# Reordering the first tiles of a decoder layer's feed-forward stage on TensorE

### What does this kernel compute?

```python
# part 1, w_gate and w_up (1376, 512), w_down (512, 1376)
s = silu(x @ w_gate.T)
s = s with the 688 entries of least |s| in each row set to 0
x = layernorm(x + (s * (x @ w_up.T)) @ w_down.T)
# part 2: cross attention with ctx (16 heads), residual, layernorm
# part 3: dense layer plus LoRA experts (top 2 of 8), residual, layernorm
```

### What does the change do?

On TensorE: the first third of tile 0's gate product goes between the first and the second weight panel, each of its four steps waiting for one unit of the first panel; the panels behind it alternate with parts of the products; x of tile 1 is turned, and the interference blocks are made, behind the second part of tile 0's up product. The fourth x is turned and the gate product of tile 2 made before the first down product, and the up product of tile 2 behind it; from tile 3 on the order is as before. The transposed product of tile 0 takes banks 3 to 5, and the units of the last up and last down panel take other banks. The last down panel's units are turned one by one within the first down product. ScalarE runs a one-column Silu before all else, takes the silu of tile 0 before the second x, and makes all four counts of tiles 1 and 2 before it evacuates the transposed product. VectorE splits the third x before it picks the first threshold, and runs the count part of tile 1's search before it splits the transposed product of tile 0.

```diff
--- before.py
+++ after.py
@@ -243,7 +243,7 @@
 
         def turned_bank(t, g):
 
-            return ps[:, g, :]
+            return ps[:, g if t else 3 + g, :]
 
         score_ps = [ps[:, 0, :], ps[:, 1, :]]
         ptr_ps = [ps[:, 2, :], ps[:, 3, :]]
@@ -362,6 +362,7 @@
         GATE_UP = range(0, unit_end[5])
         GATE, UP = range(0, unit_end[2]), range(unit_end[2], unit_end[5])
         DOWN = range(unit_end[5], unit_end[8])
+        UP_LAST = range(unit_end[4], unit_end[5])
         DOWN_PANELS = [range(unit_end[n - 1], unit_end[n]) for n in (6, 7, 8)]
         REST = range(unit_end[8], len(units_all))
         NUNITS = len(units_all)
@@ -373,6 +374,10 @@
         REST_BANKS = (0, 1, 2, 3, 0, 1, 2, 3, 5, 3, 4, 5, 3, 4, 5, 3, 4, 5, 3, 5, 3, 4, 2)
 
         def bank_of(u):
+            if u in UP_LAST:
+                return (4, 5, 7, 6)[u - UP_LAST[0]]
+            if u in DOWN_PANELS[2]:
+                return (7, 3, 4)[u - DOWN_PANELS[2][0]]
             if u in GATE_UP or u in DOWN:
                 return (3, 4, 5, 7)[u % 4]
             return REST_BANKS[u - REST[0]]
@@ -659,7 +664,9 @@
                     pe.wait_ge(sm["xT_lo"], 1)
                 if t == 2:
                     pe.wait_ge(sm["bias_done"], 2)
-                if t >= 3:
+                if t == 3:
+                    pe.wait_ge(sm["xT_lo"], 3)
+                if t >= 4:
                     pe.wait_ge(sm["y1_done"], t - 2)
                 for c in range(KC):
                     ins = nc.tensor.transpose(M0[:, c * P:(c + 1) * P], xs[:, t, c * P:(c + 1) * P], ident[:])
@@ -673,6 +680,8 @@
             def gate_part(t, n):
                 cols = slice(n * 512, min(I, n * 512 + 512))
                 for c in range(KC):
+                    if t == 0 and n == 0:
+                        pe.wait_ge(*evac_of(c))
                     ins = mm3(gate_ps[:, cols], [v[:, c, :] for v in xT2[t % 2]], [v[:, c, cols] for v in wg2],
                               c == 0, c == KC - 1)
                 if n == 2:
@@ -688,14 +697,14 @@
                 if n == 2:
                     ins.then_inc(sm["up_mm"], 1)
 
-            def gate_up(t):
+            def gate(t):
 
                 pe.wait_ge(sm["xT_lo"], t + 1)
                 pe.wait_ge(sm["silu_done"], t)
                 for n in range(3):
                     gate_part(t, n)
-                if t + 1 < NT:
-                    x_turn(t + 1)
+
+            def up(t):
                 pe.wait_ge(sm["prod_done"], t)
                 for n in range(3):
                     up_part(t, n)
@@ -704,7 +713,9 @@
 
             def h_turn_down(t, beside=()):
 
-                if t + 1 < NT:
+                if t == 0:
+                    pe.wait_ge(sm["prod_done"], 2)
+                elif t + 1 < NT:
                     pe.wait_ge(sm["silu_done"], t + 2)
                 pe.wait_ge(sm["masked"], t + 1)
                 for g in range(3):
@@ -715,7 +726,7 @@
                         m = min(P, I - i0)
                         ins = nc.tensor.transpose(bank[0:m, r * P:(r + 1) * P], prod[t % 2][:, i0:i0 + m], ident[:])
                     ins.then_inc(sm["hT_mm"], 1)
-                pe.wait_ge(sm["xT_lo"], min(t + 3, NT))
+                pe.wait_ge(sm["xT_lo"], 4 if t == 0 else min(t + 3, NT))
                 if t >= 1:
                     pe.wait_ge(sm["y1_done"], t)
                 for c in range(IC):
@@ -726,9 +737,10 @@
                     mm(M0[:, :], hT2[0][0:m, c, :], wdT2[0][0:m, c, :], start=False, stop=False)
                     if beside:
                         beside[c]()
-                    if t == 0 and c == 2:
-                        pe.wait_ge(sm["prod_done"], 2)
-                        panel_units(8)
+                    if t == 0 and 2 <= c <= 4:
+                        if c > 2:
+                            pe.wait_ge(sm["hT_low"], c - 2)
+                        turn_units(DOWN_PANELS[2][c - 2:c - 1], 0)
                     if t == 0 and c == 7:
                         pe.wait_ge(*evac_of(DOWN[-1]))
                 for c in range(IC):
@@ -746,26 +758,26 @@
 
             x_turn(0)
             panel_units(0)
+            pe.wait_ge(sm["xT_lo"], 1)
+            gate_part(0, 0)
             panel_units(1)
-            pe.wait_ge(sm["xT_lo"], 1)
-            panel_split(0)
-            gate_part(0, 0)
             panel_units(2)
             panel_split(1)
             gate_part(0, 1)
             panel_units(3)
-            panel_units(4)
             panel_split(2)
             gate_part(0, 2)
-            panel_units(5)
-            x_turn(1)
-            pe.wait_ge(*evac_of(last_in(3, len(GATE_UP))))
+            panel_units(4)
+            pe.wait_ge(*evac_of(last_in(3, unit_end[4])))
             panel_split(3)
             up_part(0, 0)
-            interference_blocks()
-            pe.wait_ge(*evac_of(last_in(4, len(GATE_UP))))
+            panel_units(5)
+            pe.wait_ge(*evac_of(last_in(4, unit_end[5])))
             panel_split(4)
             up_part(0, 1)
+            pe.wait_ge(*evac_of(last_in(6, unit_end[5])))
+            x_turn(1)
+            interference_blocks()
             pe.wait_ge(*evac_of(last_in(5, len(GATE_UP))))
             panel_split(5)
             up_part(0, 2)
@@ -782,11 +794,17 @@
             for n in range(3):
                 pe.wait_ge(*evac_of(last_in(3 + n, unit_end[7])))
                 up_part(1, n)
-            for t in range(NT):
-                if 2 <= t + 1 < NT:
-                    gate_up(t + 1)
-                if t < NT - 1:
-                    h_turn_down(t)
+            x_turn(3)
+            gate(2)
+            h_turn_down(0)
+            up(2)
+            h_turn_down(1)
+            for t in range(3, NT):
+                gate(t)
+                if t + 1 < NT:
+                    x_turn(t + 1)
+                up(t)
+                h_turn_down(t - 1)
 
 
             def turn4(bank, src, done):
@@ -1145,10 +1163,12 @@
                                                bias=bias[:, 2 * half_ + f:2 * half_ + f + 1])
                 ins.then_inc(sm[done], 1)
 
+            act.wait_ge(sm["pool_const"], 1)
+            nc.scalar.activation(re[:, 0:1], ident[:, 0:1], ACT.Silu)
             x_evac(0)
             units_hi(act, GATE_UP)
+            silu(0)
             x_evac(1)
-            silu(0)
             for i in range(COUNTS):
                 count(0, i)
             units_hi(act, DOWN_PANELS[0])
@@ -1156,10 +1176,15 @@
             for t in range(NT):
                 if t + 1 < NT:
                     silu(t + 1)
-                    if t + 2 < NT:
+                    if t + 2 < NT and t != 1:
                         x_evac(t + 2)
                     count(t + 1, 0)
                     count(t + 1, 1)
+                if t < 2:
+                    count(t + 1, 2)
+                    count(t + 1, 3)
+                if t == 0:
+                    x_evac(3)
                 if t == NT - 1:
                     act.wait_ge(sm["up_mm"], NT)
                     units_hi(act, WK)
@@ -1171,7 +1196,7 @@
                 h_evac(t)
                 if t == 0:
                     units_hi(act, DOWN_PANELS[2])
-                if t + 1 < NT:
+                if 2 <= t < NT - 1:
                     count(t + 1, 2)
                     count(t + 1, 3)
 
@@ -1521,17 +1546,22 @@
             search_first()
             units_lo(dve, DOWN_PANELS[1])
             search_second()
+            x_lo(2)
             search_pick()
             apply_mask(0)
             for t in range(NT):
                 if t + 1 < NT:
-                    if t + 2 < NT:
+                    if 2 <= t < NT - 2:
                         x_lo(t + 2)
                     product(t + 1)
-                    h_lo(t)
                     if t == 0:
+                        x_lo(3)
+                        search_count(1)
+                        h_lo(0)
                         units_lo(dve, DOWN_PANELS[2])
-                    search_count(t + 1)
+                    else:
+                        h_lo(t)
+                        search_count(t + 1)
                     if t + 1 == NT - 1:
                         units_lo(dve, WK)
                         pair_lo(0, ps[:, 4, :], "cT_done", "cT_lo", ctxT2)
```

### What did one profiled run look like?

One profiled execution on the slowest core, in us unless ns is written; L12 is line 12 of the kernel. 1 busy time (PEld: TensorE's weight loads), 2 busy tenths in 40 slices (PEclk: granted clock), 3 DMA queues, 4 the chain that ended last, 5 costly groups with the idle time before them and its releaser, 6 DMA issues.

```text
span 560.5 us, 9009 instructions
## 1 busy us (share of the span) xinstructions
PE 531.6 (95%) x3188; PEld 456.8 (81%) x3188; DVE 385.1 (69%) x939; ACT 267.2 (48%) x496; POOL 111.6 (20%) x286
## 2 busy tenths in 40 slices
PE   4999889999999999989889999999999999989995
PEld 4888778888888888978778998889988899868763
DVE  2668774766768585875665767866577766878855
ACT  3576426253442626424924565345654455545631
POOL 6010103022130304001412031220312202221211
PEclk9999899999999999999999999999999999999999
DMA  8840020000000004703100001000000000000001
GB/s 247 270 164 2 5 71 2 0 1 1 1 1 1 0 1 154 222 2 129 60 1 1 1 1 39 20 2 19 2 2 19 1 1 21 1 20 2 20 0 39
DMA packets 15311, 21.66 MB, mean 39 GB/s; under 512 B 4952, under 2 KB 5464, under 8 KB 15264
## 3 DMA queue, kind: packets, MB, share of 16 engines
q1 hardware_dynamic: 15104, 21.06, 11.5%
q0 software_dynamic: 160, 0.01, 0.2%
HBM read 18.96 MB, written 2.10 MB: 38 GB/s over the span
## 4 chain that ended last, share of the span: by engine, by line
PE 85%; DVE 7%; issue 3%; ACT 2%; DMA 2%; POOL 1%; DVEq 0%; SPq 0%; POOLq 0%; ACTq 0%
PE ps L638 14%; PE ps L640 13%; PE ps L639 13%; PE ps L908 8%; PE ps L884 8%; PE ps L652 5%; PE ps L894 4%; PE ps L725 4%; PE ps L726 3%; PE ps L738 3%; PE ps L716 2%; DMA setup_d<-in_L_attn_w_gate 2%; PE ps L794 2%; PE ps L841 1%; PE ps L865 1%
## 5 line engine op out<-in xcount | busy, mean ns | idle before, releaser
L1183 ACT ACTIVATE attn_p<-attn_d 128x512 f32<-128x512 f32 x64 | 40.2, 628 | 69.6 <-DVE attn_d L1576 69.6
L638 PE MATMUL ps<-ffn_w,ffn_x 128*128 128x512 f32 (+1 forms) x192 | 73.0, 380 | 0.0
L640 PE MATMUL ps<-ffn_w,ffn_x 128*128 128x512 f32 (+1 forms) x192 | 71.1, 370 | 0.0
L639 PE MATMUL ps<-ffn_w,ffn_x 128*128 128x512 f32 (+1 forms) x192 | 71.0, 370 | 0.0
L884 PE MATMUL ps<-attn_d 128*128 128x256 f32 x256 | 66.8, 383 | 0.5 <-POOL attn_d L547 0.5
L1567 DVE TENSOR_REDUCE smax<-ps 128x8 f32<-128x512 f32 x64 | 44.0, 687 | 29.1 <-PE ps L884 28.5
L1126 ACT ACTIVATE lbT<-ffn_mag,tneg 128x1376 fp8e4<-128x1376 f32 x32 | 46.2, 1442 | 18.1 <-POOL tneg L528 17.1
L908 PE MATMUL ps<-attn_vx,attn_d 128*128 128x66 f32 x384 | 49.4, 271 | 2.6 <-DVE attn_rows L1602 2.1
L884 PEld LDWEIGHTS ps<-attn_d 128*128 128x128 f32 x256 | 45.1, 190 | 7.9 <-issue 2.4
L908 PEld LDWEIGHTS ps<-attn_vx,attn_d 128*128 128x128 f32 x384 | 46.6, 192 | 4.4 <-issue 3.2
L1576 DVE TENSOR_TENSOR attn_d<-ps,smax 128x512 f32<-128x512 f32 x64 | 44.2, 691 | 2.2
(11 more groups left out here) (245 smaller groups left out, 1189.2 us busy)
## 6 DMA issues: line engine op xcount, KB each, us to landing
setup_d<-in_L_attn_w_gate SPq DMA_DIRECT2D x2, 1024.0 KB, 8.1
out<-attn_d SPq DMA_DIRECT2D x8, 256.0 KB, 2.0
attn_m<-in_ctx SPq DMA_DIRECT2D x6, 256.0 KB, 3.2
setup_d<-in_L_attn_w_up SPq DMA_DIRECT2D x1, 1024.0 KB, 13.9
setup_a<-in_L_attn_w_up SPq DMA_DIRECT2D x1, 1024.0 KB, 16.3
setup_h<-in_L_attn_w_down SPq DMA_DIRECT2D x1, 1024.0 KB, 14.0
setup_a<-in_L_attn_w_down SPq DMA_DIRECT2D x1, 1024.0 KB, 5.1
xs<-in_x SPq DMA_DIRECT2D x1, 1024.0 KB, 6.5
```

Source lines behind the costliest of these rows:

```text
L638: mm(dst, a[1], b[0], start=first, stop=False)
L639: mm(dst, a[0], b[1], start=False, stop=False)
L640: return mm(dst, a[0], b[0], start=False, stop=last)
L1183: nc.scalar.activation(pr[g % 2], sub[g % 2], ACT.Exp).then_inc(sm["exp_done"], 1)
```

### What were the times without the change?

| | |
|---|---|
| time, median of 3 (lowest to highest) | 561.24 us (560.45 to 561.96) |
| profiled execution: its time, its span | 562.25 us, 560.5 us |
| TensorE matmul busy | 531.6 us (95%) |
| VectorE busy | 385.1 us (69%) |
| ScalarE busy | 267.2 us (48%) |
| mean granted TensorE clock | 0.995 |
| TensorE's share of the chain that ended last | 85% |

### Did it help?

Change in run time: +0.75%.

The changed kernel takes 565.5 us (median of 4, 565.27 to 567.9) against 561.57 us (median of 4) for the kernel before on the same chip: a ratio of 1.0075, 95% interval 1.005 to 1.0101. I had forecast 557.2 us. The profiled execution took 567.9 us, span 566.1 us; it is the slowest of the four, and the other three took 565.27 to 565.65 us.

The account below looks back on a forecast made before the run. TensorE, busy 95% of the span, sets the end: 561.2 - 2.0 - 1.7 - 1.5 - 2.1 + 2.5 + 0.9 = 557.3 us. Predicted 557.2 us, between 555.0 and 559.8.

Parts of the forecast that it names:

- 2.0 us of wait for the mask: Transposes of the first down product: their 2.0 us wait for the mask goes, as tile 2's gate product fills it.
- 1.5 us for the bank of the fourth x: Turning the fourth x: its 1.5 us wait for the first residual sum goes, as it now precedes the down product.
- 1.7 us of slow clock: Behind the mask wait: granted clock 0.76 over 7.1 us returns to 1.00, saving 1.7 us.
- 2.1 us at the start: First weight panels: a third of tile 0's gate fills the gap, 1.6 us, plus 0.5 us for panels no longer back to back.
- tile 1's search might leave the mask late: Second down product: if VectorE's search ends late, TensorE waits, then runs slower; about 562.5 us; slower overall given 0.04.
- the folded biases would wait about 2.5 us: Folded biases: less work covers VectorE's x split behind the interference blocks, adding about 2.5 us.
- Half a chance of 1.7 us: Behind the folded biases' wait: the clock may drop again, half a chance of 1.7 us, counted as 0.9 us.

### Why was the prediction wrong?

**What the change gains was read rightly.** The forecast took 5.2 us off for the first down product (2.0 us of wait for the mask, 1.5 us for the bank of the fourth x, 1.7 us of slow clock) and 2.1 us at the start. With both new waits removed (tile 2's thresholds put ahead of the first 1/std on GpSimd, and TensorE's old order from the fourth panel to the end of tile 0's up product) and all the rest of the change in place, the kernel takes 555.34 us against 561.91 us before: 6.6 us less. In that trace the stretch from the end of tile 1's up product to the start of tile 3's gate product is 35.3 us (59.06 to 94.39) and was 40.2 us before (61.06 to 101.30): 4.9 us of the 5.2. The end of tile 1's up product itself comes 2.0 us earlier (59.06 against 61.06), of the 2.1 forecast for the start. The split of these 2.0 us was partly luck: about 1.3 us are there when the folded biases start (37.87 against 39.14), and 0.7 us come behind them, mostly where a panel of the down weights is turned in 1.91 us and no longer in 2.36, a place that the prediction didn't name. That the second panel ran at the lower clock before was read from its 3.67 us alone; the profile prints a granted clock of 1.00 for that stretch.

**The step that failed: the second down product had no term in the sum.** The prediction looked for danger there, but on VectorE: tile 1's search might leave the mask late, which would give about 562.5 us, and by its count the mask is ready with about a microsecond to spare. That was so: VectorE ended the mask at 89.88, and the transposes started without a wait at 90.85. But it never asked what has to happen between the transposes and the product: ScalarE has to copy the transposed values out, and the change puts four counts of tile 2 ahead of that copy. Two counts stood there before, and ScalarE then waited 3.16 us for the transposes before it copied. Nor was GpSimd followed at all: it computes the thresholds that the counts need, and in its queue tile 2's thresholds stand behind the 1/std of tile 0's first layernorm, which is ready only after VectorE has searched tile 1's threshold and added tile 0's residual. Before the change this order cost nothing, as tile 2's gate product was made behind the first down product: its magnitudes were ready at 85.3 us and the 1/std at 85.75, as these rows of the kernel before show (L506 is the 1/std, L1126 a count, L1091 the copy):

```profile
85.11 0.18 ACT L1107 ACTIVATION_READ_ACCUMULATOR ffn_mag<-ffn_prod 128x1 f32 x1
85.17 0.58 POOL L506 TENSOR_TENSOR rstd<-veps,half 128x1 f32<-128x1 f32 x1
86.10 1.44 ACT L1126 ACTIVATE lbT<-ffn_mag,tneg 128x1376 fp8e4<-128x1376 f32 x1 [0.32 <-POOL tneg L521]
...
92.89 1.52 ACT L1091 ACTIVATE ffn_h<-ps 128x512 fp32r<-128x512 f32 x4 [3.16 <-PE ps L716]
```

With the gate product moved ahead, the magnitudes were ready at 80.9, but the first count started only at 88.31, the fourth ended at 97.3, and TensorE stood idle for 5.7 us.

**This late copy is the main cause of the slowdown.** The stretch from those transposes to tile 3's gate product grew from 9.05 us (92.25 to 101.30) to 16.27 us (90.85 to 107.12): 5.7 us of wait and 1.6 us for matmuls at the lower clock (2.1 to 2.9 us in the three other traces that have this wait). Putting tile 2's thresholds ahead of that 1/std on GpSimd, with all four counts where the change put them, took the wait away and the time from 565.5 to 559.9 us. Putting only two of the counts back behind the copy cut the wait to 1.5 us and gave 560.34 us. The cause is therefore the late first threshold together with the counts ahead of the copy; either remedy alone removes most of it.

**The second cause was foreseen.** The prediction said that the folded biases would wait about 2.5 us, since less work now lies between the interference blocks and the x split behind them. It was 2.39 us. Half a chance of 1.7 us was set for a slow clock behind it. Of four traces with this wait, two show the drop. These rows give its price in the changed kernel (the first two are of its first trace, the last two of its second): from the start of the folded biases to the next panel's transposes TensorE took 7.64 us in the first trace and 4.67 us in a second one, in which the clock stayed at 1.00:

```profile
40.34 1.86 PE L636 MATMUL ps<-bcol,blk 128*128 128x2 f32 x8 [2.39 <-DVE ffn_x L1475]
...
47.98 1.91 PE L657 MATMUL ps<-ident,setup_h 128*128 128x128 f32 x16
...
40.00 1.05 PE L636 MATMUL ps<-bcol,blk 128*128 128x2 f32 x8 [2.40 <-DVE ffn_x L1475]
...
44.67 1.91 PE L657 MATMUL ps<-ident,setup_h 128*128 128x128 f32 x16
```

So the drop cost 3.0 us in the first trace. It cost 1.6 us in the other trace that has it, and nothing in two: 1.1 us on average, near the 0.9 of the sum. With the old order of the fourth panel to the end of tile 0's up product the wait is gone, and the kernel is 2.4 us faster with the later wait still there, 4.6 us without it. Why the clock falls in some executions and not in others was not found.

**The sum as it should have been:** 561.6 (before) - 4.9 (first down product) - 2.0 (start) + 2.4 (early wait) + 1.1 (its clock, mean of four traces) + 5.7 (late wait) + 2.2 (its clock, mean of four traces) = 566.1 us, against 565.5 and 566.2 measured.

### What carries over to other kernels?

When work is moved ahead on the busiest engine, follow every producer that its next step needs, through each in-order queue, the quiet ones above all. Here GpSimd was busy 20% of the span and still set the time, as an instruction that waited 20.44 us in its queue held up those behind it. And when operations are put ahead of a copy that the busiest engine waits for, date the start of the first one, not only the sum of their lengths.

### What did the runs show of the hardware that was not expected?

The same wait doesn't always cost the same. After the 2.4 us wait TensorE's granted clock was 0.61 over 8.6 us in one trace of the changed kernel and stayed at 1.00 in another, with the same instructions before it. In the first it fell to 0.50 at about 39.9 us, while the engine was still idle; in a third trace, with two counts moved, it fell at about 41 us, some 2 us after the wait had ended. With the 5.7 us wait it fell in all four traces that have it; with a wait of 1.5 us at that same place it did not fall (one trace). So the price of such a wait is its length plus nothing, or plus 1.6 to 3.0 us.

The clock also fell late in the program in some executions, far from all that was changed. From 545 to 552 us it was 0.76 in the second trace of the changed kernel (upper row) and 1.00 in the first (lower row):

```profile
545.00:552.00 7.00, 7.00 (x28) 4.69 (x27) 3.78 (x16) 3.48 (x7) 1.05 (x3) 0.76 0.00 1
...
545.00:552.00 7.00, 7.00 (x33) 4.46 (x32) 3.45 (x13) 3.22 (x6) 2.11 (x6) 1.00 0.00 1
```

From the start of tile 3's gate product to the end of the span the eight traces take 458.8 to 460.4 us, though TensorE's order there is the same in all of them.

The first weight panel's arrival also varied: TensorE waited 4.4 us for it in one profiled execution and 1.9 to 2.5 us in the other seven, with the same loads. That shifts all that follows; how much of the spread between single executions it makes was not measured.
